# Six matmuls and two products for the last twelve pairs, gathers without pauses, and units placed anew in a pairwise-interaction kernel

**Profiler page.** How to read it: one execution, slowest core, us unless ns; L and a number is a source line. 1 busy time by engine, 2 the same in 40 slices (tenths; PEclk the granted TensorE clock), 3 DMA queues, 4 the chain that set the end, 5 groups by cost and what they waited for, 6 DMA issues and landing times.

```text
span 806.4 us, 18469 instructions
## 1 busy us (share of the span) xinstructions
PE 751.5 (93%) x5352; PEld 443.1 (55%) x5352; DVE 701.8 (87%) x680; ACT 709.3 (88%) x5517; POOL 560.4 (69%) x593
## 2 busy tenths in 40 slices
PE   1678888899999999999999999999999999999998
PEld 1443535466565564666566565665556665655646
DVE  1369977798999989998999999999899989998994
ACT  0368788989999989999999989999899989999995
POOL 7788777777777777777777777787778777771110
PEclk9989999999999999999999999999999999999999
DMA  1546311111111111111111110111011101110000
GB/s 34 146 135 192 109 27 27 27 26 24 26 25 25 24 24 24 26 24 24 25 24 25 25 25 22 27 25 24 22 24 26 26 22 24 25 26 0 2 1 0
DMA packets 33142, 28.09 MB, mean 35 GB/s; under 512 B 19721, under 2 KB 20753, under 8 KB 33041
## 3 DMA queue, kind: packets, MB, share of 16 engines
q0 software_dynamic: 16384, 16.81, 9.3%
q1 hardware_dynamic: 16656, 10.11, 4.5%
HBM read 26.87 MB, written 0.01 MB: 33 GB/s over the span
## 4 chain that ended last, share of the span: by engine, by line
PE 81%; POOL 6%; issue 5%; DVE 5%; ACT 2%; DMA 1%; DVEq 0%; POOLq 0%
PE T L669 33%; PE T L657 20%; PE psE L618 11%; PE psZ L689 11%; POOL E_low L391 5%; PE psE L603 4%; DVE prod L540 1%; DVE prod_t L519 1%; ACT prod L469 1%; DVE z L565 1%; DVE prod L545 1%; PE T L705 1%; PE psZ L613 1%; DMA E_low<-tbl,idx 1%; POOL pause L407 0%
## 5 line engine op out<-in xcount | busy, mean ns | idle before, releaser
L469 ACT ACTIVATE prod<-prod 128x64 f32<-128x64 f32 x2688 | 642.8, 245 | 8.0 <-DVE prod L537 6.3
L469 ACT ACTIVATION_READ_ACCUMULATOR prod<-prod 128x1 f32 x2688 | 514.7, 191 | 0.0
L669 PE MATMUL T<-kst,eT 64*128 64x512 f32 (+3 forms) x2304 | 336.5, 418 | 12.2 <-ACT eT L444 4.4
L391 POOL DMA_INDIRECT E_low<-tbl,idx x256 | 242.1, 946 | 88.9 <-issue 56.1
L391 POOL DMA_INDIRECT E_high<-tbl,idx x256 | 242.0, 945 | 82.8 <-issue 57.4
L519 DVE TENSOR_TENSOR prod_t<-T,eT 128x1024 f32<-128x1024 f32 x192 | 233.3, 1218 | 27.1 <-PE T L657 27.0
L537 DVE TENSOR_TENSOR prod<-T,E_low 128x1024 f32<-128x1024 f32 x192 | 230.6, 1217 | 21.4 <-PE T L669 21.4
L669 PEld LDWEIGHTS T<-kst,eT 64*128 64x128 f32 x2304 | 179.7, 189 | 96.3 <-issue 54.7
L657 PE MATMUL T<-eT,kst 64*128 64x256 f32 x1536 | 211.1, 395 | 6.6 <-issue 4.1
L657 PEld LDWEIGHTS T<-eT,kst 64*128 64x128 f32 x1536 | 141.7, 189 | 92.4 <-issue 44.3
L565 DVE TENSOR_REDUCE z<-prod 128x12 f32<-128x768 f32 (+7 forms) x161 | 136.9, 876 | 0.0
(11 more groups left out here) (43 smaller groups left out, 213.3 us busy)
## 6 DMA issues: line engine op xcount, KB each, us to landing
kst<-K_T SPq DMA_DIRECT2D x28, 256.0 KB, 3.0
E_low<-tbl,idx POOLq DMA_INDIRECT x256, 2.4
E_high<-tbl,idx POOLq DMA_INDIRECT x256, 2.4
w<-W_top SPq DMA_DIRECT2D x1, 1024.0 KB
kst<-K_T SPq DMA_DIRECT2D x4, 192.0 KB, 2.8
w<-W_top SPq DMA_DIRECT2D x1, 512.0 KB
z<-dense_ctx SPq DMA_DIRECT2D x16, 8.0 KB
idx<-ids SPq DMA_DIRECT2D x1, 224.0 KB, 4.7
```

The source lines that it names most:

```text
L391: nc.gpsimd.indirect_dma_start(out=embeddings(t, b, g)[:, f % GF, :], out_offset=None, in_=tables[f], in_offset=bass.IndirectOffsetOnAxis( ...
L469: last = nc.scalar.activation(x, x, ACT.Copy, accum_out=z[:, b, Z_COLUMNS[s][m]:Z_COLUMNS[s][m] + 1])
L669: last = nc.tensor.matmul(T[:, s_ring(t, n), bank + m * D:bank + (m + w) * D], eT[rows, i // 2, b * P:(b + 1) * P], kst[rows, at + m * D:a ...
```

**Old kernel.**

| | us |
|---|---|
| median of 3 runs | 807.44 (807.36 to 808.29) |
| profiled execution | 808.23 |
| its span, first to last instruction | 806.4 |
| TensorE busy | 751.5 (93%) |
| ScalarE busy | 709.3 (88%) |
| VectorE busy | 701.8 (87%) |
| GpSimd busy | 560.4 (69%) |

**Computes.**

```python
e = jnp.stack([tbl_0[ids[:, 0]], ..., tbl_31[ids[:, 31]]], axis=1)   # 2048 x 32 x 64
p, q = e[:, ROW_IDX], e[:, COL_IDX]                                    # 496 pairs i < j
z = jnp.einsum('bne,hne,bnh->bn', p, kernel, q)                        # kernel 64 x 496 x 64
h = jnp.concatenate([z, dense_ctx], axis=1)                            # 2048 x 512
h = jnp.maximum(h @ W_top1 + b_top1, 0.0)                              # 512
h = jnp.maximum(h @ W_top2 + b_top2, 0.0)                              # 256
y = h @ W_top3                                                         # 2048 x 1
```

**Change tried.** In second steps the pairs of a block of four fields 0 to 3 are dealt out anew: row half 0 holds (0,1), (0,2), (0,3), which share field 0 and so make one matmul of 192 columns; row half 1 holds (3,2), (1,2), (1,3), one of 64 and one of 128. With two blocks of four that is six matmuls. The order in `products` is now by column and then by row half (192, 64, 128, 192, 64, 128); for the other kinds it stays. The right-hand fields no longer form one regular pattern, so VectorE makes two products, of 256 and 512 columns. The swap of banks goes. `keep_apart` and the memsets go from GpSimd's queue. In `ORDER` a cross and a turned step change places (9 and 10), and at the end s33 and f33. Couples 0 and 7 are halved and 8 no longer is; in the last group 0 and 3 are halved besides. Three units and two of the last group's move by a step or two.

```diff
-LAST_SUM_LAG = 4
-ORDER = ("f00 f00 t01 s00 t01 s00 c01 c01 c01 t01 c01 t01 f11 s11 t02 f11",
+LAST_SUM_LAG = 6
+ORDER = ("f00 f00 t01 s00 t01 s00 c01 c01 c01 c01 t01 t01 f11 s11 t02 f11",
...
-         "c03 t13 c03 t13 t23 c03 t23 c03 c13 c13 t23 f33 t23 s33 s33 f33")
+         "c03 t13 c03 t13 t23 c03 t23 c03 c13 c13 t23 s33 t23 s33 f33 f33")
-PAUSE_AFTER = 4
...
-HALVED_SHARE = {15: 7, 26: 7, 31: 8, 19: 5, 28: 7, 11: 5}
-HALVED = (1, 3, 5, 8, 10, 13, 15, 18)
+HALVED_SHARE = {15: 7, 26: 7, 31: 8, 19: 5, 28: 7, 11: 5, 29: 5}
+HALVED = (0, 1, 3, 5, 7, 10, 13, 15, 18)
-HALVED_LAST = (1, 2, 5, 6, 7, 9, 10, 12, 15, 16, 17)
+HALVED_LAST = (0, 1, 2, 3, 5, 6, 7, 9, 10, 12, 15, 16, 17)
-TR_STEP = (-14, -10, -6, -3, 6, 8, 24, 26)
+TR_STEP = (-13, -10, -6, -3, 6, 8, 24, 27)
-MLP_STEP = {('l1', 0): 76, ('l1', 1): 81, ('l1', 2): 86, ('l1', 3): 95, ('l2', 0): 99, ('l2', 1): 107, ('l3', 0): 110}
-LAST_STEP = {('l1', 0): 76, ('l1', 1): 80, ('l1', 2): 86, ('l1', 3): 95, ('l2', 0): 101, ('l2', 1): 108, ('l3', 0): 111}
+MLP_STEP = {('l1', 0): 76, ('l1', 1): 81, ('l1', 2): 86, ('l1', 3): 95, ('l2', 0): 99, ('l2', 1): 107, ('l3', 0): 112}
+LAST_STEP = {('l1', 0): 76, ('l1', 1): 81, ('l1', 2): 86, ('l1', 3): 95, ('l2', 0): 101, ('l2', 1): 108, ('l3', 0): 110}
...
-            a, halves = GS - 1, [[(f[i + 4 * k], f[j + 4 * k]) for k in (0, 1) for i, j in ((2, 1), (0, 2), (0, 3))],
-                                 [(f[i + 4 * k], f[j + 4 * k]) for k in (0, 1) for i, j in ((1, 0), (3, 1), (3, 2))]]
+            a, halves = GS - 1, [[(f[i + 4 * k], f[j + 4 * k]) for k in (0, 1) for i, j in ((0, 1), (0, 2), (0, 3))],
+                                 [(f[i + 4 * k], f[j + 4 * k]) for k in (0, 1) for i, j in ((3, 2), (1, 2), (1, 3))]]
...
             for f in range(GF):
                 gather(0, 0, 0, f)
-                if f % PAUSE_AFTER == PAUSE_AFTER - 1:
-                    keep_apart(f // PAUSE_AFTER)
...
-            for n, (g, b, f) in enumerate(first, GF):
+            for g, b, f in first:
                 gather(0, g, b, f)
-                if n % PAUSE_AFTER == PAUSE_AFTER - 1:
-                    keep_apart(n // PAUSE_AFTER)
...
-                    rights = bass.AP(right.tensor, right.offset, [list(right.ap[0]), [D, 2], [4 * D, 2], [1, 3 * D]])
-                    last = nc.vector.tensor_tensor(p.rearrange("p x (k m) h -> p x k (m h)", k=2),
-                                                   ts[:, :, 0:6, :].rearrange("p x (k m) h -> p x k (m h)", k=2), rights, ALU.mult)
+                    p, ts = [v.rearrange("p x (k m) h -> p x k (m h)", k=2) for v in (p, ts[:, :, 0:6, :])]
+                    rights = bass.AP(right.tensor, right.offset + D, [list(right.ap[0]), [D, 2], [4 * D, 2], [1, D]])
+                    nc.vector.tensor_tensor(p[:, :, :, 0:D], ts[:, :, :, 0:D], rights, ALU.mult)
+                    rights = bass.AP(right.tensor, right.offset + 2 * D, [list(right.ap[0]), [0, 2], [4 * D, 2], [1, 2 * D]])
+                    last = nc.vector.tensor_tensor(p[:, :, :, D:3 * D], ts[:, :, :, D:3 * D], rights, ALU.mult)
...
-                parts = [runs(half) for half in halves]
-                order = [(x, *part) for both in zip(*parts) for x, part in enumerate(both)]
-                order += [(x, *part) for x in (0, 1) for part in parts[x][min(map(len, parts)):]]
+                order = sorted(((x, *part) for x in (0, 1) for part in runs(halves[x])), key=lambda part: (part[2], part[0]))
...
-                    bank = bank_of(kind, x) * BANK
+                    bank = x * BANK
```

More of the change, by code:

```diff
@@ L72, in plan @@
     return slots, order
[L75 to L82, removed]
 def runs(pairs):
@@ L276, in dlrm_tower @@
         y = sb("y", [1, 2, 2 * P], F32)
-        pause = sb("pause", [P, BANK], F32)
         T = ctx.enter_context(nc.psum_tensor("T", [P, T_RING, 2 * BANK], F32))
@@ L295, in dlrm_tower @@
         ones_1 = sem("ones_1")
-        paused = sem("paused")
         bank_full = sem("bank_full")
@@ L401, in halve @@
                 nc.gpsimd.tensor_tensor(p[:, :, :, 0:D // 2], p[:, :, :, 0:D // 2], p[:, :, :, D // 2:D], ALU.add).then_inc(half_done, 1)
[L403 to L407, removed]
             nc.gpsimd.memset(ident[:, :], 0.0).then_inc(ident_0, 1)
@@ L774 @@
     for s, ((kind, *_), halves) in enumerate(slots):
-        W1z[columns[s]] = W1[[number(i, j) for i, j in placed(kind, halves)]]
+        W1z[columns[s]] = W1[[number(i, j) for i, j in halves[0] + halves[1]]]
     W1z[dense_at] = W1[pairs:]
```

**Estimate beforehand.** TensorE was taken as the bound, except at the seam between groups and the start. Start -6.0, six groups -4.8 and last group -0.4 made -11.2 from 808.23: 797.0 profiled, median forecast 796.6, range 790 to 802.5.

**After the run.** Change in run time: -1.1%.

The changed kernel takes 798.38 us as a median (797.81 to 799.00, four runs) beside 807.48 for the kernel before; the ratio is 0.9885, 95% interval 0.9868 to 0.9902. The forecast was 796.6 with a range of 790.0 to 802.5. The profiled execution took 798.75, of which 796.6 are its span. Two of the four executions, the profiled one among them, had a mean granted clock of 0.989 and spans of 796.6 and 796.9, the other two 0.994 and 795.7 and 795.9; the kernel before was profiled at 0.989 too, so the two traces can be compared.

What follows compares the result with a forecast made beforehand.

Steps and rivals of the forecast that it cites:

- Six matmuls: Second steps on TensorE: rows 64 to 127 keep eight loads and 0.89 us a step, so the gain is zero.
- Units placed anew: Between the seams: 25 runs of full rows become 22 a group, saving 0.6 us; 0.4 in the last group.
- Halving the first pair: Seam between groups: step 6 no longer waits for the product of step 3, gaining 0.38 us a group.
- The second product: VectorE's extra instruction costs 0.09 us, counting only at steps 59 and 61: 0.18 a group (0.16 to 0.44).
- The start: Without pauses, gathers come earlier and TensorE's waits shrink: 6.0 us gained, bounds 3.0 and 7.0.
- would make -7: Start, second group: the 2.33 us wait at 151.29 and two slow steps behind it vanish, before GpSimd's lag is counted.
- the stand that the prediction worked out: Second group: VectorE, there at 146.8, stands until GpSimd's first-pair halving, queued behind three gathers, ends about 148.1.
- ScalarE's backlog: First group: ScalarE's column sums delay a copy TensorE needs; 1.9 to 2.2 us gained to step 58, start 3.0 if lasting.
- Last group and tail: Last group gains 0.4 us from two joins of units; its tail stays as it is.
- Rival 1: Both row halves' loads share a path, so six matmuls shorten second steps: 5.8 us gained, 790.8; chance 0.12.
- Rival 3: Second steps slow as unlike matmul widths hold each other up: mild form 803, chance 0.05; full form 824, chance 0.07.
- Rival 2: The start keeps most of its waits, or VectorE takes the seam: 801.4 us; chance 0.15.

Runs made afterwards that it cites:

- e1: Changed kernel with its second steps as before: eight matmuls, one product of 768 columns, old matmul order and bank swap; 797.23 us, ratio 0.9873.
- e2: Changed kernel with the twelve pairs of a second step dealt evenly, matmuls of 192, 128 and 64 columns in each row half; 793.38 us, ratio 0.9835.
- e4: Changed kernel with the old halving table: VectorE sums the first pair whole, pair 8 halved instead of 7, two fewer in the last group; 799.31 us.
- e9: Changed kernel with a group's last four own-pair steps in the old order (f33 s33 s33 f33); 797.21 us, ratio 0.9878.
- e8: Kernel before without its sixteen pauses between gathers, nothing else changed; 800.79 us, ratio 0.9914.
- e10: Changed kernel with the first pair halved by GpSimd from the third group on instead of the second; 796.37 us, ratio 0.9861.
- e7: Changed kernel with VectorE taking eight instead of six columns of each cross step in the first group's first twelve steps; 797.88 us, ratio 0.9878.

**Why the prediction was right, and where it was off.**

**Six matmuls, zero on TensorE: right, and right in that the half with four matmuls holds the step.** e1 has the same group to 0.01, and e2 shows the half. That this half is held by its loads was too simple: in e2 six loads a half would make 0.67 at 0.11 each, and the halves take 0.88. That the streaming of 192 and 128 columns stands between them is likely, but no run here separates it.

**Units placed anew, 0.6 a group: right (0.56).** The 0.2 of entering and leaving a run of full rows came out at each of the three joins (0.20, 0.16, 0.20).

**Halving the first pair, 0.38 a group: right** in the changed kernel, where steps 3 to 7 of the seam bring the gain from 0.29 to 0.69, that is 0.40; 0.45 by e4.

**The second product, 0.18 a group: wrong, it was 0 in this kernel.** The slots are 0.33 and 0.60 (317.98, 318.31 and 318.91 in the trace), 0.93 against 0.87, so 0.06 an instruction and not 0.09. And the step that put steps 59 and 61 into VectorE's unbroken stretch failed, because the new order made a break in that stretch, and the break took it in: e1, with short products, waits at the same place, 0.33 instead of 0.20. In e9, where VectorE has no break, the group gives back 0.06 between steps 59 and 63.

**The order of the last four steps, which the forecast gave nothing: wrong, it costs 0.21 a group.** I looked at it for the tail alone ("f33 is last before and after") and not for the seam, where it puts two products of 0.93 ahead of two of 1.13 while TensorE takes its time over the second steps. This and the second product nearly cancel: 0.60 + 0.38 - 0.18 = 0.80 was forecast, and 0.56 + 0.40 - 0.27 = 0.69 came, the 0.27 being the gain lost from step 59 to step 63 of VectorE's products (0.20 of new waiting, the rest as in e9).

**The start, 6.0: 5.23 came, of parts of another size.** The pauses alone are worth some 6.6 (e8); the step that "would make -7" had them and the moved sum of the first pair at 7 together. The halving in the second group takes some 1.2 of it (e4, e10; in e7 it shows as the stand of 3.95), the stand that the prediction worked out. That leaves 5.4, near the 5.23 that came. The stretches at 1.2 GHz the sum didn't hold at all. They explain why single starts differ by 1 to 2 us, but not the missing 0.8, for the two traces between which it is counted had the same mean clock, 0.94 from 10 to 165 us. ScalarE's backlog was there (a wait of 2.90 before step 14): by VectorE's products step 14 came 2.6 earlier than in the kernel before, and step 18 only 1.6 earlier, where 1.9 to 2.2 was forecast, because of the lower clock behind that wait. But e7 shows that taking the backlog away moves the end by little. So as the bound of the start it was the wrong engine: what lasts from the first group to the second is decided by GpSimd's queue.

**Last group and tail: 0.42, forecast 0.4.** From VectorE's last product to the end it is 15.50 instead of 15.66, so 0.16 of it came in the tail, for which the forecast had nothing.

**Rivals.** Rival 1 fell with e1. Rival 3 fell in both forms: the period shows no loss, and the matmuls at 341.97 and 342.10 start in another order than the program has them. The Trainium skill, "TensorE: Matmul & The Clock Gate", Part 3, says that matmuls start and end in program order; the rows don't agree, for matmuls on different row halves. Rival 2 came in part: VectorE took 0.27 a group at the seam, and the start kept some waits.

In sum the forecast was 1.8 too low as a median: 0.8 in the start, 6 x 0.11 = 0.7 in the groups, 0.3 around the span.

**What to carry over.**

Work that runs on two halves of TensorE's rows is as long as the fuller half, so count each half by itself and deal evenly before you merge. An order chosen for one place (the tail) is repeated at every seam: ask there which engine is through first. A queue that lags far behind in the start passes on whatever is put into it later, so leave out new work for its engine until it has caught up; and count a stretch at the lower clock behind a wait like those here (2 to 3 us) as possible, not as certain, and as costly only where TensorE ends last. Before you read a microsecond out of two traces, compare their granted clocks and the other executions of both kernels.

**What was not expected of the hardware.**

Two matmuls on different row halves run as two streams. In the changed kernel the stream of one half was 0.25 us ahead of the other by the end of a second step (341.97 and 342.22), past the border of a step. Behind the run of full rows that follows, the lead is gone.

The granted clock fell to 1.2 GHz behind a wait in one execution and not in another that had the same wait at the same microsecond. The Trainium skill, the same page, Part 1, says that the window of the gate is free-running and isn't reset when a kernel starts, so that the moment at which the clock changes varies; the two traces agree. Times of kernels that differ in the first group alone can hold one to two microseconds of this, and so can the start of a single trace; the settled groups, at 1.00 in every trace, hold none.
